# Four edits at the two ends of a convolution kernel: products of ones, taps by GpSimd's queue, eight residual tiles, transfers of two steps

## The chip, the cores and the metric

The kernel runs on the 8 cores of one Trainium2 chip. Each core computes two of the 16 images. The metric is the device time of the slowest core in microseconds (us); the times given are medians of runs, and the profile is one execution, taken by the hardware profiler on its slowest core.

## What is computed

```
def _dwconv(x, w, b, pad):
    y = conv(x, w, padding=pad, feature_group_count=x.shape[1])   # depthwise
    return y + b[None, :, None, None]
xm = _dwconv(x, w7, b7, 3) + _dwconv(x, w5, b5, 2) + _dwconv(x, w3, b3, 1)
y = mean(xm, axis=(2, 3))
y = relu(y @ fc1_w.T + fc1_b)
y = sigmoid(y @ fc2_w.T + fc2_b)
x_se = xm * y[:, :, None, None]
out = einsum('nchw,oc->nohw', x_se, w1x1) + b1x1 + x
```

x is (16, 64, 256, 256) in float32. The three depthwise kernels are summed into one of 7 by 7. The gate y needs the mean over a whole image, so an image's 1x1 product and its residual sum can start only when all of its 64 channels are convolved.

## The kernel before

**Convolution.** An image is worked in 32 pairs of channels (64 pairs p for both images). For a pair, TensorE multiplies windows of the kernel table with an image patch of 1,089 columns. Float32 precision comes from three products: table high by image high, table low by image high, table high by image low (`conv`, line 605), 12 matmuls each, 36 for a pair. ScalarE makes the high table (line 394), GpSimd the low one (line 365), VectorE the high and the low image (lines 460 and 466; for odd pairs of the second image GpSimd makes the low one, line 370). ScalarE empties the products into `Y`, which keeps the whole image (line 405).

**Kernel tables.** The tables of pairs 0 and 1 come from windows prepared by the host (`first`, 384 KB each; VectorE adds them, lines 452 and 454). For all other pairs GpSimd adds the 5 by 5 and 3 by 3 taps into the 7 by 7 ones (lines 337 and 339), spreads them into a cleared stage (line 346), SP stores the stage into a scratch in HBM (line 288) and reads the windows of each pair back as `boxes` (line 273), two transfers a pair. The clears of the tables and the stage stand on GpSimd at lines 331 to 333. The 7 by 7 and 5 by 5 taps are loaded by SP's queue (line 252), the 3 by 3 ones by ScalarE's (line 418); SP's queue has the first windows ahead of them.

**Mixing.** The 1x1 product works on an image in 16 steps u of 1 MB (0 to 15 for the first image, 16 to 31 for the second). VectorE transposes a half step out of `Y` (line 475), TensorE multiplies it with the gated weights (`mix`, line 626; 16 float32 matmuls on 32 by 64 tiles, each of which stands as two records in the profile), VectorE adds the bias and the residual tile in place (`add`, line 483), and the tile is stored (`store_out`, line 243). The steps of the first image are worked between the pairs of the second, one for two pairs; those of the second image have the chip to themselves: the last stage.

**Order around the change.** The order is written out by hand on each engine. `load_res` on SP loads the residual of step u three steps ahead in the middle and six ahead in the last stage, into one of seven tiles of 1 MB: four of `xres` and three that lie over the space of the image patches (`late`), usable once the pairs that used it are done. A load into a used tile waits for the store of its last step. At t = 31 SP waits for pair 60, loads residual 19, and then residual 18, which waits for the store of step 14; residual 20 waits for the store of step 15. GpSimd stores the steps of the first image (`store_out` at p = 2u + 34), ScalarE's queue stores those of the last stage. In the last stage each step is one load and one store of 128 rows of 8 KB; the last two steps are stored in halves. On VectorE, at iteration t, the cast and low image of pair 2t + 2 stand ahead of the first add of step t - 16, and the cast of pair 2t + 3 ahead of the second.

```
for t in range(N * STEPS):          # VectorE, lines 539 to 552
    u = t - STEPS
    if 2 * t + 2 < NP: x_hi(2 * t + 2); x_lo(2 * t + 2)
    if u >= 0: add(u, 0)
    if 2 * t + 3 < NP: x_hi(2 * t + 3)
    if u >= 0: add(u, 1)
```

Of the kernel before, what the change touches and what calls it, by code (L numbers as in the profile page):

```python
# [9 lines left out]
def conv_se_kernel(nc, blocks, resid, first, w7, b7, w5, b5, w3, b3, fc1_w, fc1_b, fc2_w, fc2_b, w1x1, b1x1, out):  # L10
# [5 lines left out]
    P = 128  # L16
    N, PAIRS, _, XN = blocks.shape
    C = 2 * PAIRS
    HC = C // 2
    STEPS = resid.shape[1]  # L20
    R = fc1_w.shape[0]
    KS = w7.shape[-1]
    HW = STEPS * P * resid.shape[3] // C
    KB = 2 * STEPS
# [11 lines left out]
    HS = 3  # L36
    BS = 6
    Z = 4 * NB
# [9 lines left out]
    with ctx:  # L48
        def sb(name, shape, dt=f32):
            return ctx.enter_context(nc.sbuf_tensor(name, shape, dt))  # L50
# [13 lines left out]
        lo = nc.alloc_sbuf_tensor_at("lo", [P, XS, XN], f32r, offset=room)  # L64
        boxes = sb("boxes", [P, BS, 2 * BOX])
        whi = sb("whi", [P, 2, 2 * TAB], f32r)
        wlo = sb("wlo", [P, 2, 2 * TAB], f32r)
        xres = sb("xres", [P, 4, Z])
# [80 lines left out]
        out_done = sem("out_done")  # L149
        NR = 7  # L150
        res_loaded = [sem("res_loaded%d" % b) for b in range(NR)]
# [27 lines left out]

        RES = [xres[:, k] for k in range(4)] + [late[:, Z * k:Z * k + Z] for k in (0, 1, 3)]  # L180
        TAIL = LAST * STEPS
        assert TAIL % 4 == 0
        res_buf, loads, pooled, stores = [], [0] * NR, [0] * NR, [0] * NR
        for u_ in range(N * STEPS):
            late_order = (0, 1, 2, 4, 3, 5, 6)
            b_ = u_ % 4 if u_ < TAIL else late_order[(u_ - TAIL) % NR]
            loads[b_] += 1

            res_buf.append((b_, loads[b_], stores[b_] or pooled[b_], stores[b_] == 0))
            if u_ < TAIL:  # L190
                pooled[b_] += 1
            else:
                stores[b_] += 2 if u_ >= N * STEPS - 2 else 1

# [36 lines left out]

        def pieces_of(u):

            return 2 if u >= N * STEPS - 2 else 1

        def store_out(eng, u):
            b = res_buf[u][0]
            pieces = pieces_of(u)
            part_ = Z // pieces
            for k in range(pieces):  # L240

                eng.wait_ge(out_done, 2 * u + 2 if pieces == 1 else 2 * u + 1 + k)
                eng.dma_start(out[u // STEPS, u % STEPS, :, part_ * k:part_ * k + part_],  # L243
                              RES[b][:, part_ * k:part_ * k + part_]).then_inc((out_pooled if u < TAIL else out_stored)[b], 16)

# [3 lines left out]
        def _(sp):  # L249
            sp.dma_start(first_raw[0], first[0]).then_inc(first_loaded[0], 16)  # L250
            for dst, src in ((k7, w7[:, 0]), (k5, w5[:, 0])):
                sp.dma_start(dst, src).then_inc(kern_loaded, 16)
            sp.dma_start(first_raw[1], first[1]).then_inc(first_loaded[1], 16)
# [21 lines left out]
            def load_res(u):  # L275
                if u >= N * STEPS:
                    return
                b, _, count, by_pool = res_buf[u]

                if count:  # L280
                    sp.wait_ge((out_pooled if by_pool else out_stored)[b], 16 * count)
                sp.dma_start(RES[b], resid[u // STEPS, u % STEPS]).then_inc(res_loaded[b], 16)

# [17 lines left out]
            for t in range(N * STEPS):  # L301
                u = t - STEPS
                load_box(2 * t + 5)
                load_x(2 * t + 4)
                load_box(2 * t + 6)
                load_x(2 * t + 5)
                if t == N * STEPS - 1:

                    sp.wait_ge(conv_done, 2 * NP - 6)
                    load_res(TAIL + 3)  # L310
                if u >= 0:
                    load_res(u + 3)
                if t in (STEPS // 4, STEPS // 2, 3 * STEPS // 4):
                    load_res(t * 4 // STEPS - 1)

            load_res(TAIL + 4)

            sp.wait_ge(conv_done, 2 * NP - 2)
            load_res(TAIL + 5)
            sp.wait_ge(conv_done, 2 * NP)  # L320
            for u in range(TAIL, N * STEPS):
                load_res(u + 6)
            for b in range(NR):
# [5 lines left out]
        def _(pool):  # L329
            nc.gpsimd.memset(ones[:, :], 1.0).then_inc(consts_made, 1)  # L330
            nc.gpsimd.memset(whi[:, :, :].bitcast(f32).rearrange("p a e -> p (a e)"), 0.0).then_inc(tabs_zeroed, 1)
            nc.gpsimd.memset(stage, 0.0).then_inc(stage_zeroed, 1)
            nc.gpsimd.memset(wlo[:, :, :].bitcast(f32).rearrange("p a e -> p (a e)"), 0.0).then_inc(tabs_zeroed, 1)
# [51 lines left out]
        def _(act):  # L385
# [31 lines left out]
            act.dma_start(patch(0), blocks[0, 0]).then_inc(x_loaded[0], 16)  # L417
            act.dma_start(k3, w3[:, 0]).then_inc(kern_loaded, 16)
            act.wait_ge(consts_made, 1)
# [23 lines left out]
            for u in range(TAIL, N * STEPS):  # L443
                store_out(act, u)

        @block_.vector
        def _(dve):
# [29 lines left out]
            def add(u, b):  # L477
                buf, loads = res_buf[u][:2]
                dve.wait_ge(res_loaded[buf], 16 * loads)
                dve.wait_ge(mix_done, 2 * u + b + 1)  # L480
                part_ = RES[buf][:, Z // 2 * b:Z // 2 * b + Z // 2]
                banks = ps_conv if second(u) else ps_mix
                nc.vector.scalar_tensor_tensor(  # L483
                    out=part_, in0=banks[:, 2 * b:2 * b + 2].rearrange("p t e -> p (t e)"), scalar=ob1[:, 0:1],
                    in1=part_, op0=ALU.add, op1=ALU.add).then_inc(out_done, 1)
# [53 lines left out]
            for t in range(N * STEPS):  # L539
                u = t - STEPS  # L540
                if 2 * t + 2 < NP:
                    x_hi(2 * t + 2)
                    x_lo(2 * t + 2)
                if u >= 0:
                    add(u, 0)
                if 2 * t + 3 < NP:
                    x_hi(2 * t + 3)
                if u >= 0:
                    add(u, 1)
                if (t + 1) % STEPS and u >= 0:  # L550
                    z_in(u + 1, 0)
                    z_in(u + 1, 1)
                if 2 * t + 3 < NP:
                    x_lo(2 * t + 3)
                if (t + 1) % STEPS == 0:
                    gate_head((t + 1) // STEPS)
# [9 lines left out]
        def _(pe):  # L566
# [63 lines left out]
            def sum_parts(n):  # L630
# [3 lines left out]
                mm(ps_se[:, 0:R], ones[:, :], part[:, :], start=True, stop=True).then_inc(se_sum, 1)  # L634

            for p in range(NP):
                u = p // 2 - STEPS
# [55 lines left out]
def _tiles(x):  # L693

    import numpy as np

    n, c, h, w = x.shape
    a = x.reshape(n, c, h // 16, 2, ROWS, w // COLS, 4, 4).transpose(0, 2, 3, 1, 6, 5, 7, 4)
    return np.ascontiguousarray(a).reshape(n, h // 16, 2 * c, 8 * w)

# [28 lines left out]
```

## Time and profile before

| | |
|---|---|
| median of 3 runs | 441.5 us (441.1 to 443.34) |
| the profiled execution's own time | 441.08 us |
| its span, first to last instruction (core 4) | 439.3 us |
| spans of the cores | 434.7 to 439.3 us |
| TensorE busy | 392.7 us (89%) |
| VectorE busy | 274.3 us (62%) |
| ScalarE busy | 120.0 us (27%) |
| GpSimd busy | 111.9 us (25%) |
| moved by DMA | 113.17 MB, mean 258 GB/s |
| loads of residuals in the last 105 us | 1,024 KB each, 15.9 to 17.4 us to landing |
| stores of the last stage | 1,024 KB each, 18.5 to 19.0 us to landing |

How to read it: a busy share is an average over stages with different limits, so the share of the whole says little; slices and windows tell which engine or whether DMA is full in a stage. "PEclk" is the granted TensorE clock as a share of full speed; its two levels are 1.2 and 2.4 GHz. "DMA share" is the mean busy share of the core's 16 DMA engines. In the page's slices, each of the 40 figures stands for about 11 us. In timelines, a bracket at the end of a row is the idle time of the engine ahead of the row and what ended it.

### The profile page before, as it was taken

The numbers are of one execution on the slowest core, as the hardware profiler recorded it, in microseconds if no ns is written. First come the engines' busy times: TensorE is split into PE (matmuls) and PEld (weight loads), VectorE is DVE, ScalarE is ACT, GpSimd is POOL, SyncE is SP. The second block draws the span as 40 slices with busy tenths as digits, with TensorE's granted clock in tenths as the row PEclk, the third lists the DMA queues.
The fourth block names the chain that finished last, engine by engine and source line by source line (L and its number), as shares of the span: only waits on it lengthen the run. The fifth ranks groups of instructions, "written<-read, shape, count | busy, mean of one in ns | idle before, by whom it ended". The sixth has DMA issues, their size and how long they took to land.

```text
span 439.3 us, 8081 instructions; the slowest of 8 cores (434.7 to 439.3 us)
## 1 busy us (share of the span) xinstructions
PE 392.7 (89%) x3344; PEld 256.9 (58%) x3344; DVE 274.3 (62%) x267; ACT 120.0 (27%) x327; POOL 111.9 (25%) x121
## 2 busy tenths in 40 slices
PE   1999999999999999999999999999998669887840
PEld 1778887887778876666666666666665212222200
DVE  3547444353534427996478675776653899997661
ACT  1134344343434343333333333333332000000000
POOL 5322212121121231444434434343333000000000
PEclk9999999999999999999999999999999696675565
DMA  6688565456447546889998999989978899999997
GB/s 177 144 221 253 179 223 182 136 209 203 138 141 263 184 127 225 275 251 283 306 316 284 301 295 319 326 301 310 296 279 263 288 346 280 333 330 317 317 397 287
DMA packets 38153, 113.17 MB, mean 258 GB/s; under 512 B 5092, under 2 KB 21092, under 8 KB 30180
## 3 DMA queue, kind: packets, MB, share of 16 engines
q1 hardware_dynamic: 32148, 78.38, 59.6%
q10 hardware_dynamic: 3664, 17.49, 11.0%
q0 software_dynamic: 2304, 16.78, 9.6%
q8 instruction: 26, 0.43, 0.4%
q14 instruction: 11, 0.09, 0.1%
HBM read 78.32 MB, written 34.31 MB: 256 GB/s over the span
## 4 chain that ended last, share of the span: by engine, by line
PE 78%; DMA 10%; DVE 6%; issue 1%; POOL 1%; DVEq 1%; ACT 0%; SPq 0%; POOLq 0%; ACTq 0%
PE ps_conv L605 67%; PE ps_mix L626 10%; DMA out_tiles<-xres 5%; DMA xres<-in_residual 4%; DVE zT L475 2%; DMA Y<-in_L_conv_w 2%; DVE late L475 2%; DVE xres L483 1%; DVE late L483 1%; PE ps_conv L626 1%; DVEq L48 1%; ACT Y L405 0%; POOL xres L346 0%; POOL Y L337 0%; POOL wlo L365 0%
## 5 line engine op out<-in xcount | busy, mean ns | idle before, releaser
L405 ACT ACTIVATE Y<-ps_conv,cbias 128x512 f32<-128x512 f32 x128 | 91.8, 733 | 208.5 <-PE ps_conv L605 193.5
L605 PE MATMUL ps_conv<-hi,whi 64*128 64x512 f32 (+1 forms) x768 | 117.9, 419 | 9.1 <-DVE hi L460 9.1
L460 DVE CAST hi<-xT 128x1089 fp32r<-128x1089 f32 x64 | 53.2, 831 | 105.6 <-PE ps_conv L605 63.1
L605 PE MATMUL ps_conv<-hi,wlo 64*128 64x512 f32 (+1 forms) x768 | 116.0, 414 | 0.9 <-POOL wlo L365 0.9
L605 PE MATMUL ps_conv<-lo,whi 64*128 64x512 f32 (+1 forms) x768 | 116.2, 415 | 0.0
L605 PEld LDWEIGHTS ps_conv<-hi,whi 64*128 64x128 f32 (+1 forms) x768 | 80.0, 189 | 41.0 <-ACT Y L405 13.0
L365 POOL TENSOR_TENSOR wlo<-boxes,whi 128x256 fp32r<-128x256 f32 x64 | 56.3, 880 | 163.4 <-ACT whi L394 163.2
L605 PEld LDWEIGHTS ps_conv<-hi,wlo 64*128 64x128 f32 (+1 forms) x768 | 81.4, 190 | 22.4 <-POOL wlo L365 1.6
L605 PEld LDWEIGHTS ps_conv<-lo,whi 64*128 64x128 f32 (+1 forms) x768 | 81.3, 189 | 21.2
L626 PE MATMUL ps_mix<-zT,w 32*64 32x512 f32 x768 | 64.8, 695 | 10.8 <-DVE zT L475 8.2
L466 DVE TENSOR_TENSOR lo<-xT,hi 128x1089 fp32r<-128x1089 f32 x48 | 64.8, 1350 | 1.7
L483 DVE SCALAR_TENSOR_TENSOR xres<-ps_mix,ob,xres 128x1024 f32<-128x1024 f32 x42 | 53.1, 1275 | 16.0 <-PE ps_mix L626 14.6
L475 DVE STREAM_TRANSPOSE zT<-Y 128x1024 f32<-128x1024 f32 x48 | 56.9, 1220 | 0.0
L626 PEld LDWEIGHTS ps_mix<-zT,w 32*64 32x64 f32 x768 | 19.4, 145 | 46.6 <-issue 37.6
L626 PE MATMUL ps_conv<-late,w 32*64 32x512 f32 x256 | 31.7, 849 | 8.4 <-DVE late L475 8.4
L370 POOL TENSOR_TENSOR lo<-xT,hi 128x1089 fp32r<-128x1089 f32 x16 | 37.5, 2342 | 0.0
L394 ACT ACTIVATE whi<-boxes 128x256 fp32r<-128x256 f32 x64 | 26.6, 416 | 8.4 <-DVE boxes L454 7.6
L626 PEld LDWEIGHTS ps_conv<-late,w 32*64 32x64 f32 x256 | 9.0, 170 | 31.1 <-issue 25.1
L405 ACT ACTIVATION_READ_ACCUMULATOR Y<-ps_conv,cbias 128x1 f32 x128 | 24.6, 192 | 0.0
L243 POOL DMA_DIRECT2D out_tiles<-xres x16 | 9.4, 585 | 58.0 <-DVE xres L483 54.4
L475 DVE STREAM_TRANSPOSE late<-Y 128x1024 f32<-128x1024 f32 x16 | 18.9, 1218 | 0.0
L483 DVE SCALAR_TENSOR_TENSOR xres<-ps_conv,ob,xres 128x1024 f32<-128x1024 f32 x10 | 12.3, 1271 | 4.1 <-DMA xres<-in_residual 4.1
(46 smaller groups left out, 41.6 us busy)
## 6 DMA issues: line engine op xcount, KB each, us to landing
xT<-in_blocks SPq DMA_DIRECT2D x63, 544.5 KB, 6.5
xres<-in_residual SPq DMA_DIRECT2D x26, 1024.0 KB, 12.2
out_tiles<-xres POOLq DMA_DIRECT2D x16, 1024.0 KB, 11.0
out_tiles<-xres ACTq DMA_DIRECT2D x8, 1024.0 KB, 19.0
boxes<-slides_scratch SPq DMA_DIRECT2D x124, 64.0 KB, 5.5
late<-in_residual SPq DMA_DIRECT2D x6, 1024.0 KB, 17.0
out_tiles<-late ACTq DMA_DIRECT2D x6, 1024.0 KB, 18.5
out_tiles<-xres ACTq DMA_DIRECT2D x4, 512.0 KB, 9.9
```

What stands on the lines that cost most here:

```text
L48: with ctx:
L243: eng.dma_start(out[u // STEPS, u % STEPS, :, part_ * k:part_ * k + part_], RES[b][:, part_ * k:part_ * k + part_]).then_inc((out_pooled i ...
L365: nc.gpsimd.tensor_tensor(inner(wlo, p), box_of(p), inner(whi, p).bitcast(f32), ALU.subtract).then_inc(wlo_done, 1)
L370: nc.gpsimd.tensor_tensor(lo[:, slot(p)], patch(p), hi[:, p % HS].bitcast(f32), ALU.subtract).then_inc(lo_pool, 1)
L394: nc.scalar.activation(inner(whi, p), box_of(p), ACT.Copy).then_inc(whi_done, 1)
L405: nc.scalar.activation(kept(n, c + a, h), ps_conv[:, (2 * p + a) % 4].rearrange("p (j m k) -> p m k j", j=JB, k=2), ACT.Identity, bias=cbi ...
L460: nc.vector.tensor_copy(hi[:, p % HS], patch(p)).then_inc(hi_done, 1)
L466: nc.vector.tensor_tensor(lo[:, slot(p)], patch(p), hi[:, p % HS].bitcast(f32), ALU.subtract).then_inc(lo_vec, 1)
L475: nc.vector.transpose(z_part(u, h), emptied(u, h)).then_inc(tz_done, 1)
L483: nc.vector.scalar_tensor_tensor(out=part_, in0=banks[:, 2 * b:2 * b + 2].rearrange("p t e -> p (t e)"), scalar=ob1[:, 0:1], in1=part_, op ...
L605: last = mm(ps_conv[:, (2 * p + a) % 4], taps, window, start=(k == 0 and rb == 0 and s == 0), stop=(k == 2 and rb == 1 and s == 2))
L626: last = mm(banks[C * j:C * j + C, q], w2[rows, h], z_part(u, h)[rows, NB * j:NB * j + NB], start=(h == 0), stop=(h == 1))
```

## The change

- TensorE multiplies a matrix of ones six times with 512 columns of ones before its first pair, into a bank whose content is overwritten before anything reads it.
- All three sets of taps are loaded by GpSimd's queue, right behind the clear of `ones`; the stage is cleared ahead of the tables.
- The tables and the boxes (now eight of them) lie in a space of two residual tiles, `late2`, so that there are eight residual tiles in four neighbouring pairs. Residual 18 goes into `late`, residuals 20 and 21 into `late2`, and the loads of 18 to 23 get new conditions.
- In HBM the residual and the output are laid out so that two neighbouring steps share a row: 128 rows of 16 KB for two steps. Steps 16 to 29 are stored in pairs, when the second is done; residuals 24 to 31 are loaded in pairs, when the pair's last store has landed. All other steps are transferred singly, as 8 KB pieces of the 16 KB rows (the last two in 4 KB halves).
- VectorE makes both adds of step 14 ahead of the casts of pairs 62 and 63.

The host's arrangement of the residual and the output follows the new layout, and is left out here.

```diff
     N, PAIRS, _, XN = blocks.shape
     C = 2 * PAIRS
     HC = C // 2
-    STEPS = resid.shape[1]
+    STEPS = 2 * resid.shape[1]
     R = fc1_w.shape[0]
     KS = w7.shape[-1]
-    HW = STEPS * P * resid.shape[3] // C
+    HW = STEPS * P * resid.shape[4] // C
     KB = 2 * STEPS
     JB = HW // KB // (ROWS * COLS)
     U = 2 * JB + 1
...
     WIN = 2 * ROWS
     XS = 5
     HS = 3
-    BS = 6
+    BS = 8
     Z = 4 * NB
     REG = HC * NB
...
         xT = nc.alloc_sbuf_tensor_at("xT", [P, XS * XN], f32, offset=room)
         hi = nc.alloc_sbuf_tensor_at("hi", [P, HS, XN], f32r, offset=room + 4 * XTN)
         lo = nc.alloc_sbuf_tensor_at("lo", [P, XS, XN], f32r, offset=room)
-        boxes = sb("boxes", [P, BS, 2 * BOX])
-        whi = sb("whi", [P, 2, 2 * TAB], f32r)
-        wlo = sb("wlo", [P, 2, 2 * TAB], f32r)
+        room2 = -(-nc.sbuf_base // 32) * 32
+        late2 = sb("late2", [P, BS * 2 * BOX + 8 * TAB])
+        boxes = nc.alloc_sbuf_tensor_at("boxes", [P, BS, 2 * BOX], f32, offset=room2)
+        whi = nc.alloc_sbuf_tensor_at("whi", [P, 2, 2 * TAB], f32r, offset=room2 + 4 * BS * 2 * BOX)
+        wlo = nc.alloc_sbuf_tensor_at("wlo", [P, 2, 2 * TAB], f32r, offset=room2 + 4 * BS * 2 * BOX + 16 * TAB)
         xres = sb("xres", [P, 4, Z])
         zT = sb("zT", [P, Z])
         sums = sb("sums", [P, C])
...
-        NR = 7
+        NR = 8
         res_loaded = [sem("res_loaded%d" % b) for b in range(NR)]
         out_pooled = [sem("out_pooled%d" % b) for b in range(4)]
...
             return (lo_pool, by_pool) if p in pool_pairs else (lo_vec, p + 1 - by_pool)
-        RES = [xres[:, k] for k in range(4)] + [late[:, Z * k:Z * k + Z] for k in (0, 1, 3)]
+        RES = ([xres[:, k] for k in range(4)] + [late[:, Z * k:Z * k + Z] for k in (0, 1)]
+               + [late2[:, Z * k:Z * k + Z] for k in range(2)])
+        TWO = [xres[:, 2 * k:2 * k + 2] for k in range(2)] + [buf[:, 0:2 * Z].rearrange("p (k e) -> p k e", k=2) for buf in (late, late2)]
+        assert BS * 2 * BOX == Z and 8 * TAB == Z
         TAIL = LAST * STEPS
         assert TAIL % 4 == 0
         res_buf, loads, pooled, stores = [], [0] * NR, [0] * NR, [0] * NR
+        def two(u):
+            return TAIL <= u < N * STEPS - 2
+        def in_two(u):
+            return u % 2 if u >= TAIL + NR else 0
         for u_ in range(N * STEPS):
-            late_order = (0, 1, 2, 4, 3, 5, 6)
+            late_order = (0, 1, 4, 5, 6, 7, 2, 3)
             b_ = u_ % 4 if u_ < TAIL else late_order[(u_ - TAIL) % NR]
-            loads[b_] += 1
-            res_buf.append((b_, loads[b_], stores[b_] or pooled[b_], stores[b_] == 0))
+            loads[b_] += 1 - in_two(u_)
+            res_buf.append((b_, loads[b_ - in_two(u_)], stores[b_ - b_ % 2] if u_ >= TAIL + NR else pooled[b_], u_ < TAIL + NR))
             if u_ < TAIL:
                 pooled[b_] += 1
+            elif two(u_):
+                stores[b_ - b_ % 2] += 1 - b_ % 2
             else:
-                stores[b_] += 2 if u_ >= N * STEPS - 2 else 1
+                stores[b_] += 2
         def second(u):
...
             return bass.AP(tab, p % 2 * 2 * TAB + BOX // 2, [[4 * TAB, P], [TAB, 2], [1, BOX]])
-        def pieces_of(u):
-            return 2 if u >= N * STEPS - 2 else 1
         def store_out(eng, u):
             b = res_buf[u][0]
-            pieces = pieces_of(u)
+            done = (out_pooled if u < TAIL else out_stored)[b]
+            rows = out[u // STEPS, u % STEPS // 2]
+            if two(u):
+                eng.wait_ge(out_done, 2 * u + 4)
+                eng.dma_start(rows, TWO[b // 2]).then_inc(done, 16)
+                return
+            pieces = 2 if u >= TAIL else 1
             part_ = Z // pieces
             for k in range(pieces):
                 eng.wait_ge(out_done, 2 * u + 2 if pieces == 1 else 2 * u + 1 + k)
-                eng.dma_start(out[u // STEPS, u % STEPS, :, part_ * k:part_ * k + part_],
-                              RES[b][:, part_ * k:part_ * k + part_]).then_inc((out_pooled if u < TAIL else out_stored)[b], 16)
+                eng.dma_start(rows[:, u % 2, part_ * k:part_ * k + part_], RES[b][:, part_ * k:part_ * k + part_]).then_inc(done, 16)
         block_ = ctx.enter_context(nc.Block())
         @block_.sync
         def _(sp):
             sp.dma_start(first_raw[0], first[0]).then_inc(first_loaded[0], 16)
-            for dst, src in ((k7, w7[:, 0]), (k5, w5[:, 0])):
-                sp.dma_start(dst, src).then_inc(kern_loaded, 16)
             sp.dma_start(first_raw[1], first[1]).then_inc(first_loaded[1], 16)
             def load_x(p):
...
                 if count:
                     sp.wait_ge((out_pooled if by_pool else out_stored)[b], 16 * count)
-                sp.dma_start(RES[b], resid[u // STEPS, u % STEPS]).then_inc(res_loaded[b], 16)
+                rows = resid[u // STEPS, u % STEPS // 2]
+                if u >= TAIL + NR:
+                    sp.dma_start(TWO[b // 2], rows).then_inc(res_loaded[b], 16)
+                else:
+                    sp.dma_start(RES[b], rows[:, u % 2]).then_inc(res_loaded[b], 16)
             def store_slides(first, end):
...
                 if t == N * STEPS - 1:
                     sp.wait_ge(conv_done, 2 * NP - 6)
-                    load_res(TAIL + 3)
                 if u >= 0:
                     load_res(u + 3)
                 if t in (STEPS // 4, STEPS // 2, 3 * STEPS // 4):
                     load_res(t * 4 // STEPS - 1)
+            sp.wait_ge(conv_done, 2 * NP - 2)
+            load_res(TAIL + 3)
+            sp.wait_ge(wlo_done, NP)
             load_res(TAIL + 4)
-            sp.wait_ge(conv_done, 2 * NP - 2)
-            load_res(TAIL + 5)
             sp.wait_ge(conv_done, 2 * NP)
-            for u in range(TAIL, N * STEPS):
-                load_res(u + 6)
+            for u in range(TAIL + 5, TAIL + 8):
+                load_res(u)
+            for u in range(TAIL + NR, N * STEPS, 2):
+                load_res(u)
             for b in range(NR):
                 sp.wait_ge(out_stored[b], 16 * stores[b])
                 if pooled[b]:
...
         @block_.gpsimd
         def _(pool):
             nc.gpsimd.memset(ones[:, :], 1.0).then_inc(consts_made, 1)
+            for dst, src in ((k7, w7[:, 0]), (k5, w5[:, 0]), (k3, w3[:, 0])):
+                pool.dma_start(dst, src).then_inc(kern_loaded, 16)
+            nc.gpsimd.memset(stage, 0.0).then_inc(stage_zeroed, 1)
             nc.gpsimd.memset(whi[:, :, :].bitcast(f32).rearrange("p a e -> p (a e)"), 0.0).then_inc(tabs_zeroed, 1)
-            nc.gpsimd.memset(stage, 0.0).then_inc(stage_zeroed, 1)
             nc.gpsimd.memset(wlo[:, :, :].bitcast(f32).rearrange("p a e -> p (a e)"), 0.0).then_inc(tabs_zeroed, 1)
...
             col = lambda v: v.rearrange("(c a) -> c a", a=1)
             act.dma_start(patch(0), blocks[0, 0]).then_inc(x_loaded[0], 16)
-            act.dma_start(k3, w3[:, 0]).then_inc(kern_loaded, 16)
             act.wait_ge(consts_made, 1)
             nc.scalar.activation(gate[:, 0:1], ones[:, 0:1], ACT.Copy).then_inc(act_warm, 1)
             act.wait_ge(act_warm, 1)
...
                 evacuate(p)
             gates(N)
             for u in range(TAIL, N * STEPS):
-                store_out(act, u)
+                if not (two(u) and u % 2):
+                    store_out(act, u)
         @block_.vector
         def _(dve):
...
             def add(u, b):
                 buf, loads = res_buf[u][:2]
-                dve.wait_ge(res_loaded[buf], 16 * loads)
+                dve.wait_ge(res_loaded[buf - in_two(u)], 16 * loads)
                 dve.wait_ge(mix_done, 2 * u + b + 1)
                 part_ = RES[buf][:, Z // 2 * b:Z // 2 * b + Z // 2]
                 banks = ps_conv if second(u) else ps_mix
...
             for t in range(N * STEPS):
                 u = t - STEPS
+                if t == N * STEPS - 2:
+                    add(u, 0)
+                    add(u, 1)
                 if 2 * t + 2 < NP:
                     x_hi(2 * t + 2)
                     x_lo(2 * t + 2)
-                if u >= 0:
+                if u >= 0 and t != N * STEPS - 2:
                     add(u, 0)
                 if 2 * t + 3 < NP:
                     x_hi(2 * t + 3)
-                if u >= 0:
+                if u >= 0 and t != N * STEPS - 2:
                     add(u, 1)
                 if (t + 1) % STEPS and u >= 0:
                     z_in(u + 1, 0)
...
                 need(pe, out_done, 2 * STEPS * (n - 1))
                 mm(ps_se[:, 0:R], ones[:, :], part[:, :], start=True, stop=True).then_inc(se_sum, 1)
+            pe.wait_ge(consts_made, 1)
+            for _ in range(6):
+                mm(ps_mix[:, 3], ones[:, :], bass.AP(ones, 0, [[P, P], [0, 4], [1, P]]), start=True, stop=True)
             for p in range(NP):
                 u = p // 2 - STEPS
...
```

## Rows read from the trace of the kernel before

**Rows 1.** The page: span, and its slices of granted clock and DMA.
```profile
span 439.3 us, 8081 instructions; the slowest of 8 cores (434.7 to 439.3 us)
...
PEclk9999999999999999999999999999999696675565
DMA  6688565456447546889998999989978899999997
GB/s 177 144 221 253 179 223 182 136 209 203 138 141 263 184 127 225 275 251 283 306 316 284 301 295 319 326 301 310 296 279 263 288 346 280 333 330 317 317 397 287
```

**Rows 2.** The chain that ended last, in order of time: start us, us, what.
```profile
19.77 144.20 PE ps_conv L605 x1150
...
168.97 1.93 PE ps_mix L626 x32
...
387.98 23.05 DMA out_tiles<-xres
...
411.04 15.89 DMA xres<-in_residual
```

**Rows 3.** Timeline of the start, GpSimd: start us, us, engine, line, work.
```profile
0.90 0.96 POOL L331 MEMSET whi<- 128x1024 f32 x1
...
1.79 2.55 POOL L332 MEMSET xres<- 64x2944 f32 x1
...
9.01 1.32 POOL L337 TENSOR_TENSOR Y<-Y 64x25 f32<-64x25 f32 x1 [3.78 <-DMA Y<-in_L_conv_w]
```

**Rows 4.** Timeline of the start, the other engines.
```profile
9.06 2.93 PE L605 MATMUL ps_conv<-hi,whi 64*128 64x512 f32 x12 [9.06 <-DVE hi L460]
...
12.91 2.93 PE L605 MATMUL ps_conv<-hi,wlo 64*128 64x512 f32 x12 [0.93 <-POOL wlo L365]
...
15.60 0.71 DVE L460 CAST hi<-xT 128x1089 fp32r<-128x1089 f32 x1
...
22.72 0.42 ACT L394 ACTIVATE whi<-boxes 128x256 fp32r<-128x256 f32 x1 [0.76 <-DMA boxes<-slides_scratch]
...
23.89 0.41 PE L605 MATMUL ps_conv<-hi,whi 64*128 64x512 f32 x1
```

**Rows 5.** Timeline of the end of the middle stage and the first mixes, TensorE.
```profile
337.29 1.68 PE L605 MATMUL ps_conv<-lo,whi 64*128 64x512 f32 x12
...
344.55 3.75 PE L626 MATMUL ps_mix<-zT,w 32*64 32x512 f32 x32 [2.67 <-DVE w L536]
```

**Rows 6.** Windows table: window, its us, granted clock, DMA share, GB/s.
```profile
326.00:332.00 6.00, 1.00 0.23 68
...
344.00:346.00 2.00, 0.50 0.52 70
...
358.00:436.00 78.00, 0.66 1.00 337
```

**Rows 7.** Timeline of the last stage, VectorE.
```profile
353.06 2.43 DVE L483 SCALAR_TENSOR_TENSOR xres<-ps_conv,ob,xres 128x1024 f32<-128x1024 f32 x2
...
357.70 2.43 DVE L483 SCALAR_TENSOR_TENSOR xres<-ps_mix,ob,xres 128x1024 f32<-128x1024 f32 x2
...
409.42 2.48 DVE L483 SCALAR_TENSOR_TENSOR late<-ps_mix,ob,late 128x1024 f32<-128x1024 f32 x2 [1.76 <-DMA late<-in_residual]
```

**Rows 8.** DMA issues (count, size, us to landing), and the page's group of GpSimd's issues.
```profile
Y<-in_L_conv_w SPq DMA_DIRECT2D x1, 6.2 KB, 7.1
...
fc1b<-in_L_conv_fc_b ACTq DMA_DIRECT2D x1, 2.0 KB, 2.7
...
L243 POOL DMA_DIRECT2D out_tiles<-xres x16 | 9.4, 585 | 58.0 <-DVE xres L483 54.4
```

**Rows 9.** Timelines around 330 us: VectorE, GpSimd, SP's queue.
```profile
323.59 0.89 DVE L460 CAST hi<-xT 128x1089 fp32r<-128x1089 f32 x1 [4.54 <-DMA xT<-in_blocks]
...
329.13 0.58 POOL L243 DMA_DIRECT2D out_tiles<-xres  x1 [5.23 <-DVE xres L483]
...
342.76 2.90 SPq L282 DMA_DIRECT2D xres<-in_residual  x2
```

More of the change, by code:

```diff
@@ L698, in _tiles @@
     a = x.reshape(n, c, h // 16, 2, ROWS, w // COLS, 4, 4).transpose(0, 2, 3, 1, 6, 5, 7, 4)
-    return np.ascontiguousarray(a).reshape(n, h // 16, 2 * c, 8 * w)
+    a = a.reshape(n, h // 32, 2, 2 * c, 8 * w).transpose(0, 1, 3, 2, 4)
+    return np.ascontiguousarray(a)
 def kernel(**inputs):
@@ L725 @@
     out = np.concatenate([r.results[k]["out_tiles"] for k in range(CORES)], axis=0)
-    out = out.reshape(n, h // 16, 2, c, 4, w // COLS, 4, ROWS).transpose(0, 3, 1, 2, 7, 5, 4, 6)
+    out = out.transpose(0, 1, 3, 2, 4).reshape(n, h // 16, 2, c, 4, w // COLS, 4, ROWS).transpose(0, 3, 1, 2, 7, 5, 4, 6)
     return np.ascontiguousarray(out).reshape(n, c, h, w)
```

## The prediction, made blind

> **What bounds the kernel now.** I read the page's slices first, then the chain of waits, then the timelines of the two ends, and the windows table last. The slices show three stages: a start in which nothing is full, a long middle, and an end in which DMA stands at 9 tenths or more in almost every slice [rows 1]. The chain of waits says who owns them. One piece of 144 us is nothing but products on line 605, and the rest of the middle alternates such pieces with mixes of 1.93 us [rows 2]; the last 50 us are chained through a store and then through the load that waited for its tile [rows 2]. So a microsecond counts where it moves the first unbroken product or where it gives DMA work in an idle moment. In the middle nothing of the change can be worth anything.
>
> At the start GpSimd is idle 3.78 us until the taps land, sums and copies them, and only then is free for the low table of pair 0 [rows 3]. TensorE waits 0.93 us for that table, and twelve products take 2.93 us where twelve take 1.68 us at the end of the middle [rows 4, 5]; the slices give a granted clock of 9 tenths or more for both [rows 1], so it is the durations that tell that the engine's first products ran at its lower level, 1.2 GHz. But that isn't what ends last. The windows of all pairs from 2 on come from a scratch written after the taps are spread (line 346), and read back: the boxes of pair 2 let ScalarE start at 22.72 us, its table is ready 0.42 us later, and TensorE's first products of that pair stand at 23.89 us [rows 4]. TensorE has 0.75 us of slack against a queue that hangs on the taps.
>
> At the other end, DMA's share is only 0.23 between 326 and 332 us, and 0.52 between 344 and 346 us [rows 6]. That is 4.6 us and 1.0 us of idle transfers in front of a stretch of 78 us at share 1.00 and 337 GB/s [rows 6]. In the last stage VectorE's steps begin at a pace of 4.64 us (353.06 to 357.70), 74 us for 16, but later it waits for residuals, 1.76 us in the row shown [rows 7]. Bytes set the end, not arithmetic.
>
> **Part 1: taps by GpSimd's queue, other order of clears.** The 5 by 5 taps take 7.1 us to land from SP's queue, 6 KB behind 384 KB [rows 8]. Now three issues stand on GpSimd behind the ones. Its issues of big stores take 0.585 us each [rows 8], so 3 x 0.585 = 1.8 us, then the clears 2.55 + 0.96 + about 0.95 (the third is of the second's size) [rows 3]: 0.9 + 1.8 + 4.5 = 7.2 us. The landing is unknown; no row shows a small transfer on this queue. Near end: it lands before the clears end, and the sum starts at 7.2 instead of 9.01, 1.8 us early. Far end: 7.1 us as on SP's queue, after the third issue at 2.2: 9.3 us, 0.3 us late. I take 1.2 us, nearer to the good end as nothing large is ahead in that queue. The high table of pair 0 needs the clears and is wanted at 9.06, its own work being 0.42 us [rows 4], so clears that end at 7.2 are covered by 1.4 us; if an issue took over 1 us instead of 0.585 that cover would be gone. Queues passed: SP issues two less ahead of the second first-window load, 1.2 us earlier for it; ScalarE's queue loses one. The page "DMA: Bandwidth & Descriptors" of the Trainium skill, in its specifications, speaks against this part: it puts the first byte of GpSimd's path at about 1 us and that of the SP and ScalarE path at 0.6 us. By that difference alone, an estimate from that page, the sum would lose some 0.4 us here; it hangs on whether the wait is the path or what is queued ahead.
>
> **Part 2: products of ones.** A mix of 32 records, eight tiles side by side, takes 1.93 us at the higher level [rows 2] and, after a wait of TensorE in which the granted clock fell to 0.50 [rows 6], 3.75 us at the lower [rows 5]; sixteen products in eight tiles are two full passes, so a product of ones is 0.96 or 1.9 us. Six take from 5.8 to 11.3 us, begun at 1 us; they end between 6.8 and 12.3 us, the next products could start at 9.06. Even 3 us late is covered, since pair 1 waits for a cast that starts only at 15.60 [rows 4], and pair 2 waits for the scratch. The higher clock saves 1.25 us for each twelve of pair 0, 3.8 us in all, but what ends last for pair 2 is the queue from the taps: only the slack is gained, some 0.6 of the 0.75 us. Parts 1 and 2 together: 1.2 + 0.6 = 1.8 us, ends 0 and 2.6.
>
> **Part 3: earlier adds and loads before 346 us.** At t = 30 both adds of step 14 now go ahead of the cast that waited 4.54 us for its image and began at 323.59 [rows 9]. So the store of step 14, issued at 329.13 behind them, goes out near 325.6, into the idle window. Behind the adds on VectorE stand the casts of pairs 62 and 63, 2.5 us late, done by 328.4; pair 62 is wanted from 327.7 with its cast done at 326.4. Nothing waits. With tile 18 in other space, SP no longer holds residuals 19 and 20 behind the landing of store 14 (two issues stand at 342.76 [rows 9]); they go at 334 to 335. The store is 1 MB, 3.1 us at 337 GB/s; I take 2.5 of its 3.1 us as moved into the idle window, and the 1.0 us at 344 as filled: minus 3.5 us. Ends: 0 and 5.6.
>
> **Part 4: pairs.** The first pair's store waits for step 17, 355.5 us, where store 16 went at 350.9. Until then DMA has loads 17 to 23 and stores 14 and 15, 9.4 MB, 28 us at 337 GB/s, from 329 to 357: just enough. Then it has only that store, 2.1 MB and 6.2 us, to about 364; the next pair's store is issued at 355.5 + 9.3 = 364.8, and the load of 24 and 25 after the landing. From issue to data some 2 us, an estimate from a transfer of 2 KB that lands in 2.7 [rows 8]. So a gap of about 2.3 us near 365. After that both queues are filled, and the gap doesn't return. Ends: 0 and 5. At the end the last load brings two steps, 4 adds of 1.24 us instead of 2; now the last load lands at 426.93 [rows 2], its adds take 2.48 [rows 7], and stores still run 9.9 us to the end of the span, which covers 2.5 us more.
>
> **Part 5: rows of 16 KB.** Half the packets for the same bytes. With 8 KB rows single slices already reach 397 GB/s [rows 1] and the loaded stretch 337, so row length isn't what holds the stretch down. Ends: a loss is excluded by nothing, 1 us; a gain up to 397/337, 11.8 us. I take 0, near the rows at full share. The page "HBM Reference" of the Trainium skill, under its specifications, gives each core of a pair about 358 GB/s, which speaks against any gain beyond it; by that the far end would be 78 x (1 - 337/358) = 4.6 us, an estimate.
>
> **Sum.** -1.8 - 3.5 + 2.3 = -3.0 us. The profiled execution took 441.08 us (span 439.3 [rows 1] and 1.8 around it), so 438.1; the median is 0.4 above it: 438.5 us. Own range of this case 436 to 440.5.
>
> **Rivals.**
> Long rows raise the rate (faster, 434.5): for it, fewer packets in the one stage that is full; against it, the share already reads 1.00. Half of 4.6 to 11.8 us, 4 us, on top of the sum.
> Nothing is left (same, 441): the taps land no earlier, and filled moments come back as other gaps; for it, the pair store waits 4.64 us for its second step. Sum of part 1 and 2 about 0.5, of 3 and 4 zero.
> The refill gaps win (slower, 444): a pair of tiles is refilled later than a single one, by the 4.64 us that its first step waits for the second and by a second MB of store, 3.1 us; that is 7.7 us, against the 4.64 that one more tile gives, so 3.1 us late at each of the four pair loads. The sum holds one gap of 2.3 us; with a gap g at each load it is 436.2 + 4g. It ends above the time of before from g = 1.3 us, and at g = 2 stands at 444. Against it: with both queues filled, a late load lets the stores run faster.
> The clock falls in the new idle moments ahead of pair 2 (same or slower, 443): each twelve then costs 1.25 us more. Four of them, 5 us, less the 1.8, is +3.2 against a tail of -1.2. Behind the wait before 344 us it stood at 0.50 [rows 6]; for moments as short as these at the start no row shows it.
>
> **How the numbers follow.** Half a per cent, 2.2 us, is about what a measurement of this kernel can tell from no change. Forecast 0.50 (0.45 of it faster), long rows 0.12, nothing left 0.24, refill gaps 0.09, clock 0.05 (0.03 of it same). Faster 0.57, same 0.32, slower 0.11. The range 434.5 to 443 takes in the long rows' case and all of the nothing-left case, and leaves the larger mishaps out.
>
> **What would show it.** The sum on GpSimd (line 337's) near 7.8 us; twelve products of pair 0 near 1.7 us; the first products of pair 2 near 22 us; the store of step 14 near 324 and DMA above 0.5 in the idle window; loads of 19 and 20 before 336; a dip in DMA near 363 to 366 and none later; 337 GB/s in the full stretch. Wrong if the pair 2 products stand at 23.5 or later, if the stretch shows over 350 GB/s, or if dips return at each pair load.

## The result and the profile after

The changed kernel took 442.75 us in the median of 20 runs, before 441.08 us in as many; ratio 1.0045, 95% interval 1.0027 to 1.0062. It is slower by half a per cent where 3 us less were forecast (438.5 us). In the ratios and means here and below, executions in which one die was disturbed are left out; of the experiments h3 has five executions, the others ten to twelve. The profiled execution took 442.94 us, its span is 441.1 us. The page and its windows table (core 0; as in [rows 1] and [rows 6]):

```profile
span 441.1 us, 8095 instructions; the slowest of 8 cores (432.5 to 441.1 us)
...
DMA  6687566547448556789999999999998999999997
GB/s 181 155 228 219 138 218 188 179 148 250 141 127 282 153 163 220 247 241 269 326 289 296 316 304 297 299 302 312 292 312 268 325 326 313 312 340 309 337 368 270
...
326.00:332.00 6.00, 1.00 1.01 418
344.00:346.00 2.00, 0.81 0.94 270
358.00:436.00 78.00, 0.72 0.99 332
```

DMA is busy between 326 and 332 us and between 344 and 346 us, where it stood at 0.23 and 0.52 on the slowest core of before. In the mean of the eight cores the share rose less, from 0.60 to 0.84 and from 0.73 to 0.99. So the idle moments were filled, and still nothing arrived at the end. The start, GpSimd's and TensorE's rows (as in [rows 3, 4]), and below them the landings of the taps:

```profile
1.01 6.83 PE L670 MATMUL ps_mix<-ones 128*128 128x512 f32 x12 [1.01 <-POOL ones L355]
...
1.33 1.70 POOL L357 DMA_DIRECT2D Y<-in_L_conv_w  x3 [0.37 <-issue]
...
8.11 1.76 PE L636 MATMUL ps_conv<-hi,whi 64*128 64x512 f32 x12 [0.26 <-DVE hi L487]
...
10.02 0.22 POOL L364 TENSOR_TENSOR Y<-Y 64x25 f32<-64x25 f32 x1 [2.65 <-DMA Y<-in_L_conv_w]
...
10.59 1.29 POOL L373 COPY xres<-Y 64x56 f32<-64x56 f32 x7
...
12.56 1.81 PE L636 MATMUL ps_conv<-hi,wlo 64*128 64x512 f32 x12 [2.69 <-POOL wlo L392]
...
14.16 2.77 PE L636 MATMUL ps_conv<-lo,whi 64*128 64x512 f32 x12
...
19.13 2.48 PE L636 MATMUL ps_conv<-hi,whi 64*128 64x512 f32 x10
...
25.56 0.41 PE L636 MATMUL ps_conv<-hi,whi 64*128 64x512 f32 x1
```

```profile
Y<-in_L_conv_w POOLq DMA_DIRECT2D x1, 12.2 KB, 6.7
Y<-in_L_conv_w POOLq DMA_DIRECT2D x1, 6.2 KB, 6.6
Y<-in_L_conv_w POOLq DMA_DIRECT2D x1, 2.2 KB, 7.4
```

The issues take 1.70 us as forecast, but each set lands 6.6 to 7.4 us after its own issue, and the third issue begins at 2.5 us and ends near 3. GpSimd, done with all its clears, waits 2.65 us for them and sums at 10.02 instead of 9.01; forecast was 7.8. TensorE, warm from the ones (its first twelve take 1.76 us), waits 2.69 us for the low table instead of 0.93, and its third twelve are back at the lower level, 2.77 us; on this core ten of pair 1 take 2.48 us.

The store of step 14, then the last stage, VectorE and the two queues (as in [rows 7, 9]):

```profile
328.33 0.76 POOL L265 DMA_DIRECT2D out_tiles<-xres  x1 [1.40 <-DVE xres L510]
...
334.52 8.02 SPq L305 DMA_DIRECT2D late<-in_residual  x4
...
358.70 0.35 ACTq L257 DMA_DIRECT2D out_tiles<-xres  x1
...
367.97 9.61 ACTq L257 DMA_DIRECT2D out_tiles<-late  x2
...
369.35 0.33 SPq L303 DMA_DIRECT2D xres<-in_residual  x1
...
401.72 2.47 DVE L510 SCALAR_TENSOR_TENSOR late<-ps_mix,ob,late 128x1024 f32<-128x1024 f32 x2 [3.69 <-DMA late<-in_residual]
...
416.06 2.48 DVE L510 SCALAR_TENSOR_TENSOR late<-ps_mix,ob,late 128x1024 f32<-128x1024 f32 x2 [4.96 <-DMA late<-in_residual]
```

Of the marks that the prediction set, the twelve products (1.76 us), the early loads (in the row of four that begins at 334.52, on a core whose last product ended 3 us later than in the profile of before), the filled window and the stretch (332 GB/s) came out. So did a dip of DMA behind 358 us, wider than the forecast 363 to 366: on core 4 the share is 0.69, 0.71 and 0.49 in three windows of 4 us up to 370. The store of step 14 went out at 328.33 instead of 329.13, forecast was 324; this core stood 3 us later. The sum on GpSimd did not come out, nor the first products of pair 2 (25.6 us, forecast 22): they come later than 23.5 us, which the prediction named as a sign of being wrong.

Pair stores go out at 358.70 and 367.97, the first pair load at 369.35. Later VectorE waits 3.69 and 4.96 us for the pair loads of 24 and 26, where single waits of 1.76 us and the like stood. These are fewer and longer waits, not more: for residuals that came by DMA it waits 10.5 us in all between 356 and 430 us, and 10.5 us on the slowest core of before.

### The profile page after: what moved, and what is told of

Same layout as the page of the kernel before. It is cut to its first block, busy times and chain, and to the rows that moved or that the text cites. A ratio compares the mean times of both kernels' runs of the same rounds, so it can differ in the third digit from the quotient of the medians.

```text
span 441.1 us, 8095 instructions; the slowest of 8 cores (432.5 to 441.1 us)
## 1 busy us (share of the span) xinstructions
PE 398.7 (90%) x3356; PEld 289.9 (66%) x3356; DVE 275.5 (62%) x267; ACT 119.8 (27%) x327; POOL 111.8 (25%) x124
## 4 chain that ended last, share of the span: by engine, by line
PE 80%; DMA 10%; DVE 5%; issue 1%; POOL 1%; DVEq 1%; ACT 0%; POOLq 0%; ACTq 0%
PE ps_conv L636 67%; PE ps_mix L657 10%; DMA late<-in_residual 4%; DMA out_tiles<-late 4%; PE ps_conv L657 3%; DVE zT L502 2%; DMA Y<-in_L_conv_w 2%; DVE late L510 1%; DVE late L502 1%; DVE xres L510 1%; DVEq L48 0%; ACT Y L432 0%; POOL xres L373 0%; POOL Y L357 0%; PE ps_mix L607 0%
## 5 line engine op out<-in xcount | busy, mean ns | idle before, releaser
L636 PE MATMUL ps_conv<-hi,wlo 64*128 64x512 f32 (+1 forms) x768 | 118.5, 414 | 2.7 <-POOL wlo L392 2.7
L636 PE MATMUL ps_conv<-hi,whi 64*128 64x512 f32 (+1 forms) x768 | 120.5, 419 | 0.3 <-DVE hi L487 0.3
L636 PE MATMUL ps_conv<-lo,whi 64*128 64x512 f32 (+1 forms) x768 | 118.8, 415 | 0.0
L636 PEld LDWEIGHTS ps_conv<-hi,whi 64*128 64x128 f32 (+1 forms) x768 | 89.1, 189 | 23.3 <-ACT Y L432 13.0
L636 PEld LDWEIGHTS ps_conv<-hi,wlo 64*128 64x128 f32 (+1 forms) x768 | 90.5, 190 | 14.4 <-POOL wlo L392 3.2
L636 PEld LDWEIGHTS ps_conv<-lo,whi 64*128 64x128 f32 (+1 forms) x768 | 90.5, 190 | 11.6
L493 DVE TENSOR_TENSOR lo<-xT,hi 128x1089 fp32r<-128x1089 f32 x48 | 67.4, 1403 | 1.7
L510 DVE SCALAR_TENSOR_TENSOR xres<-ps_mix,ob,xres 128x1024 f32<-128x1024 f32 x40 | 50.5, 1274 | 15.7 <-PE ps_mix L657 13.7
L657 PE MATMUL ps_conv<-late,w 32*64 32x512 f32 x256 | 28.2, 763 | 3.7 <-DVE late L502 3.7
L510 DVE SCALAR_TENSOR_TENSOR late<-ps_mix,ob,late 128x1024 f32<-128x1024 f32 x8 | 9.8, 1266 | 8.6 <-DMA late<-in_residual 8.6
```

The source lines that it names most:

```text
L493: nc.vector.tensor_tensor(lo[:, slot(p)], patch(p), hi[:, p % HS].bitcast(f32), ALU.subtract).then_inc(lo_vec, 1)
L510: nc.vector.scalar_tensor_tensor(out=part_, in0=banks[:, 2 * b:2 * b + 2].rearrange("p t e -> p (t e)"), scalar=ob1[:, 0:1], in1=part_, op ...
L636: last = mm(ps_conv[:, (2 * p + a) % 4], taps, window, start=(k == 0 and rb == 0 and s == 0), stop=(k == 2 and rb == 1 and s == 2))
L657: last = mm(banks[C * j:C * j + C, q], w2[rows, h], z_part(u, h)[rows, NB * j:NB * j + NB], start=(h == 0), stop=(h == 1))
```

## Experiments

Besides the ratio with its interval, a second number is used: the spans of the eight cores, averaged, as the difference to the same mean of the kernel before, plus or minus its standard error over the executions. It is less ruled by the one slowest core. The versions were measured in five groups (e1 to e4; c1, c2, e5, e6; g1 to g4; h1 to h4; i1, i2), each with the kernel before among them; the last two groups ran on other chips than the first three. Differences within a group are the firmer ones. "Mean" below is this number; "copies" is the start of line 346's row on the eight cores.

**The start alone, and the change without it.** e1 is before with the new start; e2 and g2 are the changed kernel with the start of before (the two tap loads on SP, one on ScalarE, clears in the old order, no ones).

> The kernel before with the start of the changed one alone (taps by GpSimd's queue, order of the clears, six products of ones); the last stage is that of before. Theory A (the start costs what the change lost: the taps land no earlier and TensorE waits longer for the first low table, so its clock falls again before pairs 1 and 2): ratio 1.002 to 1.005, the evacuation of pair 2 about 1 us later than before in the mean of the eight cores. Rival B (the start is neutral and the loss is in the middle or the last stage): ratio 0.998 to 1.001.

> The changed kernel with the start of before (taps by SP's and ScalarE's queues, no products of ones), all the rest kept. Theory A: ratio 0.997 to 1.001, since the last stage alone gains some 1.5 us. Rival B: ratio 1.003 to 1.006 as in the changed kernel.

> The changed kernel with the whole start of before. Theory A (the start costs about 1 us): mean of the cores' spans 1 to 2 us below the changed kernel of this call. Rival B (the start is neutral): within 0.5 us of it.

> The changed kernel unchanged, once more, as the yardstick of this call: mean of the cores' spans 0.5 to 1.5 us above before, ratio 1.001 to 1.006.

e1: ratio 1.001 (0.9984 to 1.0035), mean +0.9 ± 0.3. e2: 0.9985 (0.996 to 1.0009), mean -0.6 ± 0.3. g2: 1.0019 (0.9992 to 1.0046), +0.2 ± 0.4, beside g1, the changed kernel itself: 1.0045 (1.0014 to 1.0076), +2.3 ± 0.5. The start costs: 2.0 ± 0.6 us between g1 and g2. The evidence of e1 is weaker: its mean agrees with theory A, its ratio lies where rival B wanted it, and in its profile pair 2 is evacuated 0.3 us later than in the first profile of before (28.8 against 28.5 us in the mean of the cores), not 1 us.

**Which part of the start.** g3 leaves out the ones only; g4 brings back the tap loads, and with them the old order of GpSimd's clears; the loads in its edit:

```diff
+            for dst, src in ((k7, w7[:, 0]), (k5, w5[:, 0])):
+                sp.dma_start(dst, src).then_inc(kern_loaded, 16)
+            act.dma_start(k3, w3[:, 0]).then_inc(kern_loaded, 16)
-            for dst, src in ((k7, w7[:, 0]), (k5, w5[:, 0]), (k3, w3[:, 0])):
-                pool.dma_start(dst, src).then_inc(kern_loaded, 16)
```

> The changed kernel without the six products of ones, taps by GpSimd's queue kept. If the late taps are the cost and the ones are neutral: spread copies begin near 10.9 us as in the changed kernel, evacuation of pair 2 near 29 us, mean span within 0.5 us of it. If the ones help by the clock: mean span 0.5 us or more above the changed kernel.

> The changed kernel with the taps on SP's and ScalarE's queues and the old order of the clears, products of ones kept. If the late taps are the cost: spread copies begin near 9.8 us, evacuation of pair 2 about 1 us earlier than in the changed kernel, mean span 1 to 2 us below it and equal to the kernel with the whole start of before. If the ones are a cost: as the changed kernel.

> The kernel before with the six products of ones and nothing else. If the higher clock on pair 0 reaches the end: pair 2 evacuated 0.5 us or more earlier, mean span 0.5 to 1 us below before. If what ends last for pair 2 is the scratch: pair 2 and the mean span within 0.3 us of before.

g3: ratio 1.0055 (1.0025 to 1.0084), mean +2.3 ± 0.5, the same as g1. g4: 1.0003 (0.997 to 1.0035), -0.8 ± 0.4, 3.0 ± 0.7 us under g1, more than the 1 to 2 us expected. h4, before with the ones alone: 1.002 (1.0002 to 1.0038), +0.3 ± 0.2. So the taps are the cost. The order of the clears was not tested by itself, but all clears were done 2.65 us before the taps let GpSimd go on. The ones bring nothing in h4 and g3; only between g4 and g2, which differ in them alone, stands 1.0 ± 0.6 us in their favour, too little to count against the other two. Copies begin at 8.67 to 10.75 us before (mean 9.84), at 10.40 to 11.65 after (10.88), at 8.36 to 11.11 in g4 (10.0). That the ones can do what they should is seen in g4 on core 5 (timeline, TensorE and ScalarE):

```profile
7.95 1.77 PE L637 MATMUL ps_conv<-hi,whi 64*128 64x512 f32 x12
11.51 1.76 PE L637 MATMUL ps_conv<-hi,wlo 64*128 64x512 f32 x12 [1.79 <-POOL wlo L392]
13.11 1.67 PE L637 MATMUL ps_conv<-lo,whi 64*128 64x512 f32 x12
...
15.58 0.51 PE L637 MATMUL ps_conv<-hi,whi 64*128 64x512 f32 x1
...
21.97 0.42 ACT L421 ACTIVATE whi<-boxes 128x256 fp32r<-128x256 f32 x1 [3.69 <-DMA boxes<-slides_scratch]
```

All of pair 0 runs at the higher level (in g4 on this core alone, in h4 on four of eight) and pair 1 begins at 15.58 us, where it began at 19.28 on the slowest core of before; but the boxes let ScalarE start pair 2's table only at 21.97 us, after 3.69 us of waiting. In the mean of the cores pair 2 is evacuated from 27.9 us in g4 and from 27.8 us in g2, without ones.

**The layout alone.** Before, with single steps in the layout of rows of 16 KB.

> The kernel before with the residual and the output laid out in rows of 16 KB for two steps, every transfer still a single step of 8 KB pieces. Theory C (pieces at a pitch of 16 KB load or store more slowly, so the image patches of the second image come later and TensorE stalls at the end of the middle): ratio 1.003 to 1.008 and idle time of TensorE between 255 and 340 us. Rival (the layout is neutral): ratio 0.999 to 1.001, no such idle time on any core.

1.0006 (0.9975 to 1.0037), mean +0.5 ± 0.4: no cost that can be told from none, and none of the size that theory C wants. The middle was not free of stalls, though, as its rival had it: pairs 48 to 63 took 84.6 to 91.5 us (more on them below).

**Pairs or singles.** The edit sets `two` and `in_two` to never and lets SP load each step:

```diff
-            return TAIL <= u < N * STEPS - 2
+            return False
-            for u in range(TAIL + NR, N * STEPS, 2):
+            for u in range(TAIL + NR, N * STEPS):
```

> The changed kernel with every step of the last stage stored and loaded by itself, eight tiles and the layout kept. Theory D (waiting for the second step and for a pair's landing leaves queues empty in the last stage): ratio to before 0.997 to 1.001, some 2 us under the changed kernel. Rival (the pairs are neutral or help by their longer rows): ratio 1.003 to 1.008.

> The changed kernel with single steps in the last stage, once more. Theory D (pairs cost in the last stage): mean of the cores' spans within 0.5 us of before, against 1.5 and 2.3 us above it for the changed kernel in two calls. Rival (the first run of this was chance): 1 to 2.5 us above before.

> The changed kernel with the old taps and single steps; products of ones, eight tiles, the earlier adds and the layout kept. If the late taps and the pairs are two separate costs: mean span 1.5 to 2.5 us below before, ratio 0.994 to 0.997. If only the taps cost: as with the old taps alone, 0 to 1 us below before.

e4: 0.9995 (0.9965 to 1.0025), mean -0.2 ± 0.4. h1: 1.001 (0.9992 to 1.0027), -0.3 ± 0.3. h2: **0.9955** (0.9937 to 0.9974), -1.7 ± 0.3. The changed kernel stood at +1.5 and +2.3 (c2 and g1), so the pairs cost 2.1 us. That compares different groups, each by its own kernel before. With the old taps the pairs cost less: e2, g2 and g4, which keep them, stand at -0.6, +0.2 and -0.8, in the mean 1.4 us above h2. Taps (h1 against h2, in one group: 1.5 ± 0.4 us) and pairs are two separate costs. The windows table of core 4, first of the changed kernel, where this core has the lowest share of the eight, then of h2:

```profile
358.00:390.00 32.00, 0.76 0.86 285
390.00:428.00 38.00, 0.68 1.00 351
```

```profile
358.00:390.00 32.00, 0.79 1.01 340
390.00:428.00 38.00, 0.70 0.99 345
```

Over the eight cores DMA's share in 358 to 390 us is 0.86 to 0.99 with pairs (mean 0.93), and 1.01 or 1.02 on every core with singles: 32 us x 0.07 = 2.2 us of idle transfers. In the eight other profiles with pairs the mean share is 0.93 to 0.97, 0.8 to 2.1 us of idle transfers. From 390 us on both are full.

**Long rows.** Pairs in one transfer, but in the layout of before, two pieces of 8 KB for a partition; c2 is the changed kernel in the same group, c1 the kernel before.

> The changed kernel with pairs of steps in one transfer, but with rows of 8 KB (the layout of before, two pieces a partition). Theory E (the long rows themselves give nothing, as forecast): last stage within 0.5 us of the changed kernel's, ratio equal to it within 0.001. Rival (long rows carry the gain of the last stage): last stage 1.5 us longer or more, ratio 1.005 to 1.010.

> The changed kernel, unchanged, as a control beside the others of this call: ratio 1.003 to 1.006. Time from pair 48 to 63 1 to 2 us above 84.6 in the mean, last stage 96 to 97 us in the mean against 98 to 99 in the kernel before.

> The kernel before, unchanged, as a control with a profile of its own: ratio 0.997 to 1.003. If the stalls of the middle (time from pair 48 to pair 63 above 84.6 us) belong to the chip and not to the change, they stand here too, 1 to 2 us in the mean of the cores; if the change makes them, every core shows 84.6 us as in the first profile of before.

e5: 1.0028 (0.9996 to 1.006), mean +1.6 ± 0.3; c2: 1.0054 (1.002 to 1.0089), +1.5 ± 0.5; c1: 1.0022 (0.9995 to 1.0048), +0.2 ± 0.4. The rows of 16 KB bring nothing: from 390 to 428 us the cores move 332 GB/s in both, and the ratios, further apart than the 0.001 expected, have intervals that overlap. One expectation for c2 missed: counted from the start of the last evacuation, its last stage takes 98.9 us in the mean of the cores and that of c1 97.7 us, so here it was not shorter.

**The stalls of the middle.** In the first profile of before, pairs 48 to 63 took 84.6 us on every core (between the starts of their evacuations). In the changed one it was 84.6 to 91.7 us, mean 86.2. Core 6 had the longest (timelines of VectorE and TensorE):

```profile
314.89 0.73 DVE L487 CAST hi<-xT 128x1089 fp32r<-128x1089 f32 x1 [5.86 <-DMA xT<-in_blocks]
...
321.96 0.73 DVE L487 CAST hi<-xT 128x1089 fp32r<-128x1089 f32 x1 [3.82 <-DMA xT<-in_blocks]
...
323.80 2.36 DVE L502 STREAM_TRANSPOSE zT<-Y 128x1024 f32<-128x1024 f32 x2
...
325.18 4.76 PE L657 MATMUL ps_mix<-zT,w 32*64 32x512 f32 x32 [3.89 <-DVE zT L502]
```

A late image holds the cast, behind it stand an add and the transposes, and TensorE's mix waits 3.89 us and then runs at the lower level (granted clock 0.50), 4.76 us instead of 1.93. But e1, whose middle is that of before, shows 84.9 to 87.8 us in its profile and c1 84.6 to 87.7 us: such stalls are not the change's alone, and whether it adds to them stayed open. e6 changes the order, h3 and i1 add that to h2:

```diff
-                if 2 * t + 3 < NP:
-                    x_hi(2 * t + 3)
                 if u >= 0 and t != N * STEPS - 2:
                     add(u, 1)
                 if (t + 1) % STEPS and u >= 0:
                     z_in(u + 1, 0)
                     z_in(u + 1, 1)
                 if 2 * t + 3 < NP:
+                    x_hi(2 * t + 3)
                     x_lo(2 * t + 3)
```

> The changed kernel with VectorE's order changed in the middle: second add and both transposes of the next step ahead of the cast of pair 2t + 3, which can wait long for its image. Theory F (a late image holds the transposes and so TensorE's mix): time from pair 48 to 63 falls to 84.6 to 85 us on every core, ratio 1.5 to 3 us under the changed kernel, 0.997 to 1.001. Rival (the image itself is late for TensorE, or the time is taken back in the last stage, where DMA is full): ratio as the changed kernel, 1.002 to 1.006.

> As the one before it, with VectorE's transposes ahead of the cast of the odd pair in the middle. If the stalls of the middle (time from pair 48 to 63 above 84.6 us) reach the end: another 1 us less. If the last stage takes them back, because DMA is full there: the same as without.

> The fastest version so far once more (old taps, single steps, transposes first, all else of the change kept): ratio 0.992 to 0.997, mean of the cores' spans 2 to 4 us below before, time from pair 48 to 63 at 84.6 us on nearly every core.

e6: 0.9999 (0.9963 to 1.0034), mean -0.4 ± 0.4, 1.9 ± 0.7 us under c2. h3: **0.9943** (0.993 to 0.9956), 438.53 against 441.24 us, -3.2 ± 0.6, 1.5 ± 0.6 under h2. i1: 0.9959 (0.9932 to 0.9987), -3.0 ± 0.5. This version beats the kernel before in both groups. In h3 all cores took 84.6 us, in i1 six of eight; in e6 two still took 88.9 and 90.2, so the order doesn't cure every late image.

**What is left of part 3.** h2 with both adds of step 14 back behind the cast of pair 62.

> Old taps and single steps, with both adds of step 14 back behind the cast of pair 62. If the earlier store of step 14 carries the gain of part 3 (2.5 of 3.5 us as forecast): mean span 1.5 us or more above the version with the early adds (which stood 1.7 below before). If the gain comes from loads that are no longer held behind that store, and from the eighth tile: within 0.5 us of it, 1.2 to 2 us below before.

1.002 (0.9989 to 1.0051), mean -0.2 ± 0.6, against -1.7 ± 0.3 with the early adds. They carry about 1.5 ± 0.6 us, most of that gain; h2 and i2 are of different groups. The earlier loads and the eighth tile, which i2 keeps, fill the window from 344 to 346 us (0.99 in the mean of the cores, 0.73 before) and show no gain of their own. In the mean of the cores DMA's share between 326 and 332 us is 0.60 before, 0.70 here, 0.86 in h2 and 0.84 in the changed kernel.

## Why the prediction was wrong

**What failed first is part 1.** It took 1.2 us of gain and put the far end at 0.3 us of loss. Measured: the sum 10.02 us where 7.8 was forecast and 9.3 was the far end; in the mean of the cores copies 1.0 us later; 0.9 us lost for the start alone, and 1.5 (h1 against h2) to 3.0 us (g1 against g4) in the whole kernel. Why the whole kernel loses more than 1.0 us is not shown. Two readings were wrong. The landing was taken as short because nothing large is ahead in GpSimd's queue; it took 6.6 to 7.4 us, as long as the 7.1 us on SP's queue [rows 8], with the last issue at 2.5 us, behind the two others. Over all eight cores the three loads landed 6.1 to 8.1 us after their issue (mean 7.0), before 4.3 to 7.5 us (mean 5.5). And the 9.01 us to be beaten came from the slowest core; four other cores of the same execution summed at 6.69 to 7.09 us. The page "DMA: Bandwidth & Descriptors" of the Trainium skill, in its specifications, puts the first byte of GpSimd's path at about 1 us and that of the SP and ScalarE path at 0.6 us. The trace agrees with it in sign and shows more than that difference of 0.4 us: the landings are 1.4 us longer in the mean. Whether the path or the transfers that ran beside it made the landing long was not told apart.

**Part 2**: 0.6 us forecast, none measured (h4, g3; g4 against g2 leaves some room). Its own sentence, that the scratch ends last for pair 2, was right, and the slack it counted as gained wasn't.

**Part 3**: 3.5 us forecast; all that is left with taps and pairs undone, early adds, loads and eighth tile together, is 1.7 us, of it 1.5 by the adds. The direction and the place were right, the size double: the idle window read on core 4, 0.23, was 0.60 in the mean of the cores, 2.4 us of idle transfers and not 4.6.

**Part 4** held: a gap of 2.3 us forecast, 2.2 us of idle DMA seen in the first profile (0.8 to 2.1 in the others) and 1.4 to 2.1 us measured, ahead of 390 us only. **Part 5** held: nothing.

Together: +1.5 - 1.7 + 2.1 = +1.9 us, the mean of the measured 1.5 and 2.3. This agrees by construction, as the terms are the steps from before to h2, to h1 and to the changed kernel; taken the other way round, over g4, the pairs are worth about 1 us and the taps 3.0. Against the forecast of -3.0, parts 1 and 2 account for 3.3 us of the miss and part 3 for 1.8. The nearest rival was "nothing is left": the taps landed no earlier, and parts 3 and 4 nearly cancel. The rival of the refill gaps was not the cause; the gaps stayed one loss of 1 to 2 us. The clock rival shows in the rows (2.77 and 2.48 us), but in before two of eight cores needed 6.0 us from pair 0's evacuation to pair 1's instead of 3.9 as well, as did two in the changed kernel, and leaving out the ones changed nothing.

## What to carry to other kernels

Where all cores count, read a baseline on every core and not only on the slowest: both large terms here were sized on core 4, and most other cores left less to win (the idle window at 0.23, on the others 0.28 to 0.99; the sum at 9.01 us, on the others 6.69 to 9.41). A transfer moved to another queue takes its own landing with it; without a row of a small transfer on that queue at that load, its term should carry the full landing of the old one. Joining two steps in one transfer makes the first wait for the second; here that left DMA idle for 1 to 2 us while the queues had nothing else, and gave nothing where DMA was full already (332 GB/s with rows of 8 and of 16 KB).

## What was not expected

The sum of line 337 took 1.32 us on core 4 before and 0.22 us on core 0 after for the same 64 x 25 elements, and the copies began 1.73 us after its start before and 0.57 us after the change. So the copies of the two cores differ by 0.15 us only, though the sums differ by 1.0. The durations vary between cores of one execution too (0.22 to 1.32 us before); why stayed open. The time of pairs 48 to 63 differs by up to 7.1 us between cores of one execution; on the core that took longest two casts waited 5.86 and 3.82 us for their images.
